# The turns of a slot's new state, put one by one between the other slot's gate matmuls

## The diff under test

Six of the ten places of a round that had gates_input of one slot and then turn_new of the other get one function for both. Its first six matmuls (for r and z) are as before. Then comes the wait for the other slot's HT, and the four turns and the last three matmuls alternate, beginning and ending with a turn. The turns write P[0] of the other slot, the matmuls P[0] of this one. The signal s_in_ps, behind the last matmul, now has three turns ahead of it. The other four places are left as they were.

```diff
+            def gates_woven(S, i, l, O, ol):
+                def turned(b):
+                    last = pe.transpose(O.P[0][:, b, :], O.HT[:, b, :], IDENT[:, :])
+                    if b == GROUP - 1:
+                        last.then_inc(O.s_hn_ps, 1)
+
+                pe.wait_ge(S.s_agh, LAYERS * i + l + 1)
+                for c in (0, 1):
+                    bank = S.P[2 + c]
+                    pe.matmul(bank[:, :, :], VH[:, l, c, :], S.AGH[:, :, :], start=False, stop=False)
+                    pe.matmul(bank[:, :, :], VL[:, l, c, :], S.AGH[:, :, :], start=False, stop=False)
+                pe.wait_ge(S.s_agl, LAYERS * i + l + 1)
+                pe.matmul(S.P[2][:, :, :], VH[:, l, 0, :], S.AGL[:, :, :], start=False, stop=True)\
+                    .then_inc(S.s_r_ps, 1)
+                pe.matmul(S.P[3][:, :, :], VH[:, l, 1, :], S.AGL[:, :, :], start=False, stop=True)\
+                    .then_inc(S.s_z_ps, 1)
+                pe.wait_ge(O.s_ht, (LAYERS + 1) * i + ol + 2)
+                turned(0)
+                pe.matmul(S.P[0][:, :, :], VH[:, l, 2, :], S.AGH[:, :, :], start=True, stop=False)
+                turned(1)
+                pe.matmul(S.P[0][:, :, :], VL[:, l, 2, :], S.AGH[:, :, :], start=False, stop=False)
+                turned(2)
+                pe.matmul(S.P[0][:, :, :], VH[:, l, 2, :], S.AGL[:, :, :], start=False, stop=True)\
+                    .then_inc(S.s_in_ps, 1)
+                turned(3)
+
+            def woven(S, O, i, l, ol):
+                at(gates_woven, S, i, l, O, ol)
...
-                at(gates_input, second, n - 1, 0)
-                at(turn_new, first, n - 1, 0)
+                woven(second, first, n - 1, 0, 0)
                 at(gates_hidden, first, n - 1, 1)
                 at(aggregate, first, n - 1, 1)
                 at(gates_low, first, n - 1, 1)
-                at(gates_input, first, n - 1, 1)
-                at(turn_new, second, n - 1, 0)
+                woven(first, second, n - 1, 1, 0)
...
```

More of the change, by code:

```diff
@@ L610, in one_round @@
                 at(gates_low, second, n - 1, 1)
-                at(gates_input, second, n - 1, 1)
-                at(turn_new, first, n - 1, 1)
+                woven(second, first, n - 1, 1, 1)
                 at(gates_hidden, first, n - 1, 2)
@@ L615, in one_round @@
                 at(gates_low, first, n - 1, 2)
-                at(gates_input, first, n - 1, 2)
-                at(turn_new, second, n - 1, 1)
+                woven(first, second, n - 1, 2, 1)
                 at(gates_hidden, second, n - 1, 2)
@@ L620, in one_round @@
                 at(gates_low, second, n - 1, 2)
-                at(gates_input, second, n - 1, 2)
-                at(turn_new, first, n - 1, 2)
+                woven(second, first, n - 1, 2, 2)
                 at(gates_hidden, first, n - 1, 3)
@@ L625, in one_round @@
                 at(gates_low, first, n - 1, 3)
-                at(gates_input, first, n - 1, 3)
-                at(turn_new, second, n - 1, 2)
+                woven(first, second, n - 1, 3, 2)
                 at(gates_hidden, second, n - 1, 3)
```

## The program it belongs to

```python
def _gru_cell(m, h, w_ih, w_hh, b_ih, b_hh):
    gi = m @ w_ih.T + b_ih
    gh = h @ w_hh.T + b_hh
    i_r, i_z, i_n = jnp.split(gi, 3, axis=-1)
    h_r, h_z, h_n = jnp.split(gh, 3, axis=-1)
    r = jax.nn.sigmoid(i_r + h_r)
    z = jax.nn.sigmoid(i_z + h_z)
    n = jnp.tanh(i_n + r * h_n)
    return (1.0 - z) * n + z * h
...
A = (adj != 0).astype(x.dtype)
h = x
for l in range(weight.shape[0]):
    m = jnp.einsum('bnd,de->bne', h, weight[l])
    agg = jnp.einsum('bij,bid->bjd', A, m)
    h = _gru_cell(agg, h, w_ih, w_hh, b_ih, b_hh)
```

## The kernel as it stood

| | before |
|---|---|
| median of 3 runs | 1794.31 us (1794.13, 1794.31, 3675.9) |
| the profiled execution's span | 1800.2 us |
| PE busy | 1633.8 us, 91% |
| PEld busy | 1223.1 us, 68% |
| DVE busy | 1448.3 us, 80% |
| ACT busy | 1222.9 us, 68% |
| POOL busy | 689.2 us, 38% |
| mean granted TensorE clock | 0.978 |
| PE idle ahead of the turns of HT (L371) | 1.7 us in all, for 640 turns |
| PEld idle ahead of them, released by HT (L1141) | 19.8 us, 65 times |

### Its profile

How to read it: one execution, slowest core, us unless ns; L and a number is a source line. 1 busy time by engine, 2 the same in 40 slices (tenths; PEclk the granted TensorE clock), 3 DMA queues, 4 the chain that set the end, 5 groups by cost and what they waited for, 6 DMA issues and landing times. The chain is left out here.

```text
span 1800.2 us, 31454 instructions
## 1 busy us (share of the span) xinstructions
PE 1633.8 (91%) x10634; PEld 1223.1 (68%) x10634; DVE 1448.3 (80%) x3408; ACT 1222.9 (68%) x2368; POOL 689.2 (38%) x873
## 2 busy tenths in 40 slices
PE   4898998989989898998989989899998989989896
PEld 2576776857667586776867768576675867768575
DVE  3698787887878888787887878878787887878875
ACT  2758667586776767668676675867768686675853
POOL 1243442425434243342524424253343534425243
PEclk8999999999999999999999999999999999999998
DMA  2001000010100101000010100101001010000000
GB/s 83 19 1 42 7 30 19 1 41 6 36 10 6 35 6 41 6 17 29 0 41 6 31 16 0 41 6 41 6 11 30 6 41 6 23 24 1 13 1 12
DMA packets 57646, 35.54 MB, mean 20 GB/s; under 512 B 2944, under 2 KB 53376, under 8 KB 57600
## 3 DMA queue, kind: packets, MB, share of 16 engines
q1 hardware_dynamic: 55728, 33.76, 6.3%
q10 hardware_dynamic: 1872, 1.19, 0.2%
HBM read 26.48 MB, written 8.45 MB: 19 GB/s over the span
## 5 line engine op out<-in xcount | busy, mean ns | idle before, releaser
L917 POOL TENSOR_TENSOR HTL<-HT,HTH 128x512 fp32r<-128x512 f32 x160 | 206.2, 1289 | 394.2 <-DVE HTH L1135 306.0
L923 POOL TENSOR_TENSOR XN<-XT,HT 128x512 f32<-128x512 f32 x160 | 222.3, 1389 | 120.8 <-ACT XT L766 120.8
L902 POOL TENSOR_TENSOR VE<-MV,EPSILON 128x4 f32<-128x4 f32 x128 | 35.0, 273 | 566.3 <-DVE MV L1012 566.3
L763 ACT ACTIVATE XT<-P,BRZ 128x512 f32<-128x512 f32 x160 | 110.4, 690 | 171.6 <-PE P L543 171.4
L503 PE MATMUL P<-HTH,WHHH 128*128 128x512 f32 x480 | 215.1, 448 | 0.0
L504 PE MATMUL P<-HTH,WHHL 128*128 128x512 f32 x480 | 189.3, 394 | 0.0
L1108 DVE SCALAR_TENSOR_TENSOR T<-P,BHH,XT 128x512 f32<-128x512 f32 x160 | 119.0, 744 | 79.1 <-ACT XT L763 79.1
L748 ACT ACTIVATE SC<-SC 128x512 f32<-128x512 f32 x256 | 146.7, 632 | 48.8 <-DVE SC L1062 48.1
L522 PEld LDWEIGHTS P<-A,H 128*128 128x128 f32 x1280 | 164.2, 191 | 15.4 <-ACT H L776 3.5
L1062 DVE TENSOR_TENSOR SC<-P,ADJT 128x512 f32<-128x512 f32 x256 | 162.8, 684 | 11.9 <-PE P L465 11.9
L522 PE MATMUL P<-A,H 128*128 128x128 f32 x1280 | 168.9, 275 | 0.0
(11 more groups left out here) (117 smaller groups left out, 4205.4 us busy)
## 6 DMA issues: line engine op xcount, KB each, us to landing
XIN<-in_x SPq DMA_DIRECT2D x32, 256.0 KB, 2.8
ADJ<-in_adj SPq DMA_DIRECT2D x32, 256.0 KB, 2.8
CAP<-cap_dram SPq DMA_DIRECT2D x32, 256.0 KB, 3.2
out<-OUT SPq DMA_DIRECT2D x32, 256.0 KB, 2.3
SC<-in_w2t ACTq DMA_DIRECT2D x1, 320.0 KB, 3.5
SC<-in_wiht ACTq DMA_DIRECT2D x1, 192.0 KB, 3.8
SC<-in_whht ACTq DMA_DIRECT2D x1, 192.0 KB, 4.9
W<-in_w ACTq DMA_DIRECT2D x2, 64.0 KB, 4.8
```

The lines of the kernel that those rows point to most:

```text
L917: pool.tensor_tensor(S.HTL[:, :, :], S.HT[:, :, :], S.HTH[:, :, :].bitcast(F32), ALU.subtract).then_inc(S.s_htl, 1)
L923: pool.tensor_tensor(S.ZH[:, :, :], S.ZG[:, :, :], S.HT[:, :, :], ALU.mult)\
```

## On the chip

Change in run time: +2.4%.

The changed kernel took 1839.39 us (median of four executions, 1839.03 to 1840.57), the kernel before 1796.47 us in the runs beside it (median of four executions; one of them took 3675.9 us and is left out of the ratio, and the median of the other three is 1794.31 us). The ratio is 1.0238, with a 95% interval of 1.022 to 1.0256: the kernel became 2.4% slower, by 43 us, or 0.45 us for each of the 96 places (6 in each of 16 rounds). In the later runs the kernel before took 1797.01 us, which gives 42 us.

What follows compares the result with a forecast made beforehand. TensorE was taken to set the time, with the chain through the other engines almost as long. 6 turns in 16 rounds at 0.5 us make 48 us; at 0.4 us, 39 us, hence 1833 us, 2.2% slower, range 1802 to 1852 us.

Steps and rivals of the forecast that it cites:

- TensorE is full where the change acts, so a wait there goes to the end: From 966 to 997 us TensorE is busy 30.98 of 31.00 us, with no idle time to take up a wait.
- The turns themselves cost the same, woven or in a block: At the changed places no work is removed: four turns take 0.44 us in one block, the three matmuls 0.68 us.
- The size of one wait: Wait for HT, 0.68 us earlier in TensorE's order: about 0.46 us, 0.56 us at the next turn; 0.5 us in the sum.
- Part comes back: VectorE's work slides and some waits overlap those for AGL, so 0.4 us a turn is taken: 39 us, not 48 us.
- The n gate's signal, three turns later: Behind the last n matmul on TensorE, the signal comes three turns later; no size was given.
- The other way: Turns between long matmuls hide weight loads, 0.05 instead of 0.11 us: 0.2 us saved at 96 places, 1773 us; no own chance.

## Review

### Why the prediction was right

The main cause of the 43 us is the wait for the other slot's new state HT, put ahead of three matmuls that do not need it. With the wait alone moved there, and the order of before kept, the kernel took 1839.56 us against 1839.39 us of the changed one and 1797.01 us of before.

**TensorE is full where the change acts, so a wait there goes to the end.** Right. Before, TensorE was busy for 30.98 of 31.00 us of such a stretch; after, for 29.00 of 30.60 us. The instructions are the same, and the time from the gates_hidden behind one place to that behind the next, within a round, was 5.57 to 5.67 us before and 6.05 to 6.10 us after (means of the 16 rounds). Not quite full, though: the stretch before held short waits for HT and for its fp32r part HTH that count as busy time. At the first of a round's six places the next gates_hidden started 1.42 us after the first of the three n matmuls (967.03 to 968.45), where the instructions alone need 1.05 us.

**The turns themselves cost the same, woven or in a block.** Right, though the 0.44 us that was read for a block of four turns held some 0.08 us of waiting for HTH; where HTH was there, the block took 0.36 us, 0.09 us a turn. With HT's wait taken away (the turns reading a constant tile) the woven order took 1797.39 us and the block 1795.21 us, and three n matmuls with four turns took 1.06 and 1.05 us at the same place of a round. In the changed kernel, where they start from a wait, they take 1.11 us. The Trainium skill, "TensorE: Matmul & The Clock Gate", section "Back-to-back issue gap", says the spacing of matmuls is set by the weight load and the matmul together, some 81 ns at 128 columns and 131 ns at 512; the trace agrees that a turn costs more than its columns (0.09 us, where 128 of 512 columns would be 0.06 us of 0.23 us, an estimate), but its 512-column matmuls stand 0.23 us apart, and here the measurement decides.

**The size of one wait.** HT was read to be 0.46 and 0.56 us too late for the new place, at the last two of a round's six places. In the trace of after the six places of a round have 1.06, 0.73, 0.74, 0.66, 0.74 and 0.64 us between the last z matmul and the first turn, 0.23 us of it the normal spacing: 3.19 us of waits, 0.53 us each, against the 0.5 us of the sum. That the mean comes so near is partly luck: the first place, which was not read, has 0.83 us (before, HT ended 0.77 us after the first n matmul had started there), and the two that were read have 0.51 and 0.41 us. Why the three n matmuls do not slip ahead of the wait: the Trainium skill, "PSUM — Partial Sum Buffer", section "Engine vs sequencer instructions", says that a weight load may overlap matmuls in flight but that matmuls start and complete in program order. The trace agrees: the turn's weight load sat idle for 0.77 us and no n matmul started in it, though their operands had been there since before the last z matmul.

**Part comes back.** Right in direction, somewhat too large in size. 3.19 us in 16 rounds would be 51 us; the measured loss is 43 us, 0.45 us a place, where the prediction took 0.4 us and 39 us. Two parts can be read from start to start, as means of the 16 rounds. From the last z matmul to the next gates_hidden the six places took 8.23 us together before and 11.33 us after: 3.10 us more, not 3.19, as the waits for HT and HTH that were there before (0.37 us at the first place, under 0.1 us at others) are no longer paid beside the new ones, while the turns and matmuls take some 0.06 us more when they start from a wait. And between the places the waits for AGL go, as foreseen: the two stretches from gates_hidden to the last z matmul that had 4.36 and 4.38 us before have 4.26 us after, 3.5 us in 16 rounds (weight loads waited for AGL 48 times before, 16 times after). Together they leave 46 us; where the last 3 us come back was not found.

That VectorE's work slides is shown by its rows at the second and third place: HT follows AGL, which follows the aggregation, the copy of H and the last turn, so it comes from one turn to the next wait with almost no gap. It is also why so little comes back: HT slides by nearly as much as TensorE is held, so the next wait is as long again.

**The n gate's signal, three turns later.** It was named and given no term. VectorE was idle for 9.1 us, 45 times, for that signal after the change. At two of the six places it also made HT later: VectorE's XN, which then began behind an operation of GpSimd and not ahead of it, took 1.47 us in place of 0.42 us, and TensorE stood 0.66 and 0.64 us between the last z matmul and the first turn, against 0.42 us with the wait moved but the signal not behind the turns. The time of the two kernels was the same (1839.39 and 1839.56 us), so leaving it out of the sum did no harm that can be measured.

**The other way.** The strongest rival was that a turn between long matmuls has its weight load hidden and costs 0.05 us in place of 0.11 us. This was to save 0.2 us a place, for 1773 us (0.2 us at 96 places is 19 us, which gives 1775 us). The woven kernel without the wait for HT was not below its partner in a block, so nothing is saved here.

The forecast was 1833 us, 2.2% slower; 1839.39 us, 2.4% slower, was measured. The terms that were a little off are the wait, 0.5 us assumed and 0.53 us measured, and the give-back, 0.1 us a place assumed and 0.53 less 0.45, 0.08 us, measured.

### What to carry to other kernels

On an engine that works in order, what a wait costs is read from what stands behind it: compare when the awaited tile is ready with the start of the first instruction that would come to stand behind the wait, and not with the instruction that needs it. And read it at every place: here HT lay 0.05 to 0.26 us ahead of its turn over the six places of a round, so the turn could move forward by next to nothing: with the wait one matmul earlier the kernel lost 8.5 us, with the wait three matmuls earlier 43 us. And look twice at an engine that seems to wait nowhere: a profile that shows 1.7 us of idle time at a wait can hide that this wait has nearly no slack; the idle time of the weight loads (19.8 us, 65 times) showed it. The distance from start to start shows what neither does: with 0.23 us as the normal spacing, 0.73 us is a wait of 0.50 us, where the profile lists 0.33 us.

### What the runs showed of the hardware

A 128-column turn adds 0.09 us to TensorE's time, whether it stands in a block (0.36 us for four, 996.12 to 996.48 before the change) or between 512-column matmuls (four turns and three matmuls in 1.06 us, 995.00 to 996.06 in the woven kernel without a wait for HT; the matmuls alone are 0.69 us). One might expect a turn whose weight load can run under a long matmul to cost its columns alone, some 0.06 us as an estimate from the 0.23 us of 512 columns; in no run did it. In the woven order a turn and the next matmul stand 0.03 us apart, and from there to the following turn it is 0.32 us (991.93, 991.96 and 992.28 after the change).

VectorE's XN (128x512, L1139) took 0.42 us where it started 0.03 us before an operation of GpSimd, and 1.47 us where it started 0.09 us after one. A delay of some tenths of a microsecond in front of it thus cost over 1 us of VectorE's time, at 31 of 32 places. That GpSimd's operation is the cause is inferred from the two starts; no run took it away.
